# Expert tiles taken block by block, in a scan-plus-mixture-of-experts kernel

### Which function is being tuned?

```python
def step(buf, q_i):                      # buf: the last 64 rows
    ki = concatenate([buf, zeros((B, 1, D))], axis=1)
    alpha = softmax(einsum('bwd,d->bw', q_i[:, None, :] * ki, w2_w) + w2_b[0], axis=1)
    v_i = einsum('bwd,bw->bd', ki, alpha)
    return concatenate([buf[:, 1:, :], v_i[:, None, :]], axis=1), v_i
...
y = tanh(v_local) * feature + feature    # then a layer norm
...
topk_scores, topk_idx = top_k(einsum('bsd,de->bse', x, router_w) + router_b, 2)
topk_gates = softmax(topk_scores, axis=-1)
...
def expert_step(acc, params):
    w1, bb1, w2, bb2, c = params
    h = relu(einsum('bsd,df->bsf', x, w1) + bb1)
    return acc + (einsum('bsf,fd->bsd', h, w2) + bb2) * c[..., None], None
...
x = x + ga * attn(h);  h = layernorm(x) * (1 + cb) + sb;  x = x + gb * ffn(h)
```

### Which lines change?

Chunks become 4, 4, 4, 3 and 1 blocks, in three DRAM regions that are used again (chunks 0 and 2, 1 and 3, 4). After each block, a table gives the tiles that are already full; only the last block of a chunk adds the part-full ones. There are 163 tiles in place of 170, 118 of them spread evenly over scan steps 0 to 11 and 45 one per tick from the last epilogue on. The fills by GpSimd are gone: the sync queue writes zeros over all regions of `xs_dram` and `y_dram` once, ahead of the scan. A tile's result goes to the rows of `y_dram` where its input lies in `xs_dram`, so that one list of slots serves scatter and gather. ScalarE's ReLU of a tile is split over two ticks in the scan. One block is combined beside each of scan steps 4 to 11; blocks 8 to 15 get buffers of their own, in the place of `h_T`, and are combined at the end. The table (17 small VectorE operations for a block, where there were 20 for a chunk) works on one partition.

```diff
-CHUNKS = ((0, 3), (3, 3), (6, 3), (9, 3), (12, 3), (15, 1))
+CHUNKS = ((0, 4), (4, 4), (8, 4), (12, 3), (15, 1))
 NCH = len(CHUNKS)
+REGION_OF = (0, 1, 0, 1, 2)
...
+RTILES = [max(G * nb + 1 for n, (_, nb) in enumerate(CHUNKS) if REGION_OF[n] == r) for r in range(NREG)]
+REGION = [128 * k for k in RTILES]
+SPARE = E - 1
+NROWS = [E * rows + 128 * SPARE for rows in REGION]
+QUOTA = [(1 if blk == CHUNKS[CHUNK_OF[blk]][0] else 8) + (14 if blk in LAST else 0) for blk in range(NBLK)]
+TILE0 = [sum(QUOTA[:blk]) for blk in range(NBLK + 1)]
+NTILES = TILE0[NBLK]
...
-TILE_TICKS = {
-    0: ((1, 2, 10), (2, 2, 10), (3, 2, 11)),
-    1: ((4, 2, 10), (5, 2, 10), (6, 2, 11)),
-    2: ((7, 2, 10), (8, 2, 10), (9, 2, 11)),
-    3: ((10, 2, 14), (11, 2, 14), (12, 2, 3)),
-    4: ((13, 0, 31),),
-    5: ((13, 31, 15),),
-}
-COMBINE = {5: (0, 1), 6: (2,), 8: (3, 4), 9: (5,), 11: (6, 7), 12: (8,), 13: (9, 10, 11, 12, 13, 14)}
-REST = (15,)
-
-TILE_AT = {}
-for _n, _runs in TILE_TICKS.items():
-    _at = [_s * TICKS + _t + _i for _s, _t, _k in _runs for _i in range(_k)]
-    assert len(_at) == NT[_n]
-    for _i, _u in enumerate(_at):
-        assert _u not in TILE_AT
-        TILE_AT[_u] = TILE0[_n] + _i
-TILE_CHUNK = [n for n in range(NCH) for _ in range(NT[n])]
-TAIL_TICKS = max(TILE_AT) - (FINAL + 1) * TICKS + 1
+PER_BLOCK = {0: 9, 1: 8, 2: 11, 3: 12, 4: 8, 5: 8, 6: 11, 7: 12, 8: 8, 9: 8, 10: 11, 11: 12}
+COMBINE = {4: 0, 5: 1, 6: 2, 7: 3, 8: 4, 9: 5, 10: 6, 11: 7}
+OWN = 8
...
+TICK_OF = [s * TICKS + STEP0 + 16 * k // n for s, n in PER_BLOCK.items() for k in range(n)]
+DENSE0 = len(TICK_OF)
+TICK_OF += [FINAL * TICKS + STEP0 + k for k in range(NTILES - DENSE0)]
+TILE_AT = {u: i for i, u in enumerate(TICK_OF)}
...
+HIDDEN_AT = at_stage(2, 2)
+RELU_A_AT = at_stage(3, 3)
+RELU_B_AT = at_stage(4, 3)
+OUTPUT_AT = at_stage(5, 4)
+DONE_AT = at_stage(6, 5)
+STORE_AT = at_stage(7, 6)
...
+ZROWS = 2048
+
+
+def zero_count(r):
+
+    return 16 * ((NROWS[r] + ZROWS - 1) // ZROWS)
...
+    return (5, 8, 9, 12) if s == FINAL else (STEP0 + 8, STEP0 + 14, STEP0 + 15, STEP0 + TB)
...
+        def results(blk, k, g):
+
+            if blk < OWN:
+                return yc[:, blk % 2, k, g, :]
+            return h_T[:, 2 * (blk - OWN) + k, D * g:D * (g + 1)]
...
+            def zero(dram, r, semaphore):
+                for row in range(0, NROWS[r], ZROWS):
+                    k = min(ZROWS, NROWS[r] - row) // 128
+                    sp.dma_start(dram[r][row:row + 128 * k, :].rearrange("(k p) d -> p k d", p=128),
+                                 zeros[:, :].unsqueeze(1).to_broadcast([128, k, D])).then_inc(semaphore[r], 16)
+
+            sp.wait_ge(s_const, 1)
+            for r in (0, 1, 2):
+                zero(xs_dram, r, s_xzero)
+                zero(y_dram, r, s_yzero)
...
+                if i == TILE0[blk]:
+                    sp.wait_ge(s_tabs, blk + 1)
                     for b in range(2):
-                        sp.wait_ge(s_sc[b], 128 * ((blocks - b + 1) // 2))
-                    sp.wait_ge(s_fill, 16 * NCH + 128 * (n + 1))
+                        sp.wait_ge(s_sc[b], 128 * ((blk + 2 - b) // 2))
+                    sp.wait_ge(s_xzero[REGION_OF[CHUNK_OF[blk]]], zero_count(REGION_OF[CHUNK_OF[blk]]))
...
-                sp.dma_start(y_dram[128 * i:128 * (i + 1), :], y_out[:, q, :]).then_inc(s_give[q], 16)
-
-            begun = {u - 3: i for u, i in TILE_AT.items() if i in TILE0}
+                sp.dma_start(tile_rows(y_dram, i), y_out[:, q, :]).then_inc(s_give[q], 16)
...
-            for n_th in range(NCH):
-                row = ROW0[n_th] + E * REGION[n_th]
-                pool.dma_start(xs_dram[row:row + 128, :], zeros[:, :]).then_inc(s_fill, 16)
...
+                b, n = blk % 2, CHUNK_OF[blk]
+                before = [m for m in range(n) if REGION_OF[m] == REGION_OF[n]]
+                if before and blk == CHUNKS[n][0]:
+                    pool.wait_ge(s_xTp, TILE0[CHUNKS[before[-1]][0] + CHUNKS[before[-1]][1]])
+                if blk == CHUNKS[n][0]:
+                    pool.wait_ge(s_xzero[REGION_OF[n]], zero_count(REGION_OF[n]))
...
-            def fill(n_th):
-
-                for e in range(E):
-                    pool.indirect_dma_start(xs_dram, bass.IndirectOffsetOnAxis(fill_at[:, e:e + 1], 0), zeros[:, :],
-                                            None).then_inc(s_fill, 16)
...
-                b, n_th = blk % 2, CHUNK_OF[blk]
-                pool.wait_ge(s_yslot, n_th + 1)
+                b = blk % 2 if blk < OWN else 2 + blk - OWN
+                blk0, nb = CHUNKS[CHUNK_OF[blk]]
                 for q in range(RING):
-                    pool.wait_ge(s_give[q], 16 * ring_uses(TILE0[n_th + 1], q, RING))
-                if blk >= 2:
+                    pool.wait_ge(s_give[q], 16 * ring_uses(TILE0[blk0 + nb], q, RING))
+                if 2 <= blk < OWN:
...
+                if s in COMBINE:
+                    gather(COMBINE[s])
+                rstd_of(2 * blk + 2)
                 scatter(blk - 1)
-                rstd_of(2 * blk + 2)
-                if blk - 1 in LAST:
-                    fill(LAST[blk - 1])
-                for nxt in COMBINE.get(s + 1, ())[0:2]:
-                    gather(nxt)
             rstd_of(2 * NBLK - 1)
             scatter(NBLK - 2, (0,))
             rstd_of(2 * NBLK)
             scatter(NBLK - 2, (1,))
-            fill(NCH - 2)
+            for blk in (8, 9):
+                gather(blk)
             scatter(NBLK - 1)
-            fill(NCH - 1)
-            for blk in COMBINE[FINAL + 1] + REST:
+            for blk in range(10, NBLK):
...
-            def relu(i):
-                e = expert(i)
-                act.wait_ge(s_h1, i + 1 + SEED2)
-                act.wait_ge(s_y, i + 1)
-                for f in range(FC):
+            def relu(i, half):
+                if half == 0:
+                    expert[0] = expert_of(i)
+                    act.wait_ge(s_h1, i + 1 + SEED2)
+                    act.wait_ge(s_y, i + 1)
+                e = expert[0]
+                for f in (0, 1) if half == 0 else (2, 3):
                     m = act.activation(hid[:, i % 2, f, :], ps_h[:, i % 2, 128 * f:128 * (f + 1)], ACT.Relu,
                                        bias=b1_sb[:, e, f:f + 1])
-                m.then_inc(s_hid, 1)
+                if half:
+                    m.then_inc(s_hid, 1)
...
-                ended = LAST.get(blk - 1) if blk else None
+                comb = COMBINE.get(s) if scan else None
+                e_end = epilogue_ticks(s)[3]
 
                 def place(p):
                     if blk is not None and p < 4 * TB:
                         epilogue(p, blk)
-                    if ended is not None and p % 2 == 0 and p // 2 < N_TAB - 1:
-                        table(ended, p // 2)
-                    if p % 2 and p // 32 < len(comb):
-                        combine(p % 32 // 2, comb[p // 32])
+                    if blk and p % 2 == 0 and p // 2 < N_TAB - 1:
+                        table(blk - 1, p // 2)
+                    if comb is not None and p % 2 and P_COMB <= p < P_COMB + 32:
+                        combine((p - P_COMB) // 2, comb)
...
```

More of the change, by code:

```diff
@@ L32 @@
 BY_QUADRANT_KEYS = [(g * GB + b8, k) for b8 in range(GB) for k in range(2) for g in range(G)]
-CHUNKS = ((0, 3), (3, 3), (6, 3), (9, 3), (12, 3), (15, 1))
+CHUNKS = ((0, 4), (4, 4), (8, 4), (12, 3), (15, 1))
 NCH = len(CHUNKS)
+REGION_OF = (0, 1, 0, 1, 2)
+NREG = 3
 LAST = {blk0 + nb - 1: n for n, (blk0, nb) in enumerate(CHUNKS)}
 CHUNK_OF = {blk: n for n, (blk0, nb) in enumerate(CHUNKS) for blk in range(blk0, blk0 + nb)}
[L41 to L44, removed]
-MAXJ = max(G * nb for _, nb in CHUNKS)
[L46 to L52, removed]
+RTILES = [max(G * nb + 1 for n, (_, nb) in enumerate(CHUNKS) if REGION_OF[n] == r) for r in range(NREG)]
[5 more added lines that the diff above has]
+NTILES = TILE0[NBLK]
+TILE_BLK = [blk for blk in range(NBLK) for _ in range(QUOTA[blk])]
+MAXQ = max(QUOTA)
+MAXJ = max(G * nb for _, nb in CHUNKS)
+WORDS = [(q + 7) // 8 for q in QUOTA]
+WORD0 = [sum(WORDS[:blk]) for blk in range(NBLK + 1)]
+NWORDS = WORD0[NBLK]
 RING = 8
-LEAD = 5
 WRING = 4
@@ new lines, with at_stage @@
+COMBINE = {4: 0, 5: 1, 6: 2, 7: 3, 8: 4, 9: 5, 10: 6, 11: 7}
[4 more added lines that the diff above has]
+TILE_AT = {u: i for i, u in enumerate(TICK_OF)}
+assert len(TILE_AT) == NTILES and DENSE0 == TILE0[13]
+def at_stage(sparse, dense):
+    return {u + (dense if i >= DENSE0 else sparse): i for u, i in TILE_AT.items()}
+X_AT = at_stage(1, 1)
@@ new lines @@
+HIDDEN_AT = at_stage(2, 2)
[4 more added lines that the diff above has]
+STORE_AT = at_stage(7, 6)
+READY = {0: 0, 1: 0, **{blk: (blk - 2) * TICKS + 14 for blk in range(2, NBLK)}}
+LOAD_AT, WEIGHTS_AT = {}, {}
+for _i, _u in enumerate(TICK_OF):
+    LOAD_AT.setdefault(max(_u - 6, min(_u - 1, READY[TILE_BLK[_i]])), []).append(_i)
+    WEIGHTS_AT.setdefault(max(_u - 2, min(_u - 1, READY[TILE_BLK[_i]])), []).append(_i)
```

(160 more changed lines are left out.)

130 lines of the change are left out of this document (57 added, 73 removed).

### What does the profiler show before the change?

The page is one execution under the profiler, slowest core; times in us unless marked ns, Lnnn a source line. Parts: engine busy times, 40 slices in busy tenths (PEclk is TensorE's granted clock), DMA queues, the critical chain, the costliest instruction groups (busy, mean ns, idle before and its releaser), DMA issues.

```text
span 1024.3 us, 26663 instructions
## 1 busy us (share of the span) xinstructions
PE 692.6 (68%) x8094; PEld 614.0 (60%) x8094; DVE 653.4 (64%) x3280; ACT 445.0 (43%) x1541; POOL 411.9 (40%) x575
## 2 busy tenths in 40 slices
PE   2227223269697887878796959788797964998860
PEld 2116122158577676767685858667686953898750
DVE  6492555985858686787968586887677675031033
ACT  0332211326363555545372726355564732565440
POOL 6491144722030514533332533351463236742064
PEclk9556655669888888889696979788898996899995
DMA  9940000134141434434343614243463532766552
GB/s 173 141 122 17 0 21 21 38 80 131 38 134 48 127 94 115 115 100 118 80 119 85 169 42 142 67 132 107 111 175 78 137 94 68 218 191 192 152 148 57
DMA packets 116381, 107.39 MB, mean 105 GB/s; under 512 B 15985, under 2 KB 88625, under 8 KB 116242
## 3 DMA queue, kind: packets, MB, share of 16 engines
q1 hardware_dynamic: 104242, 84.30, 33.0%
q0 software_dynamic: 9920, 20.34, 6.7%
q10 hardware_dynamic: 2080, 1.05, 0.3%
HBM read 75.22 MB, written 27.26 MB: 100 GB/s over the span
## 4 chain that ended last, share of the span: by engine, by line
PE 46%; DVE 24%; POOL 7%; SPq 7%; issue 6%; ACT 6%; DMA 3%; ACTq 0%; POOLq 0%; DVEq 0%
PE ps_h L975 14%; PE ps_y L993 10%; PE ps_wide L928 6%; SPq L399 3%; PE ps_y L994 2%; PE ps_wide L950 2%; PE ps_wide L943 2%; POOL yc L630 2%; DVE prod L1439 2%; PE ps_x L968 2%; PE ps_scan L908 2%; POOL x_sb L581 2%; DVE col L1446 2%; ACT hid L757 2%; PE ps_wide L872 1%
## 5 line engine op out<-in xcount | busy, mean ns | idle before, releaser
L975 PE MATMUL ps_h<-x_T,w_cur 128*128 128x128 f32 x1360 | 206.1, 299 | 10.1 <-issue 5.9
L975 PEld LDWEIGHTS ps_h<-x_T,w_cur 128*128 128x128 f32 x1360 | 180.8, 206 | 37.9 <-issue 27.2
L757 ACT ACTIVATE hid<-ps_h,b_sb 128x128 f32<-128x128 f32 x680 | 195.3, 378 | 7.6 <-issue 7.1
L993 PE MATMUL ps_y<-w_sb,hid 128*128 x1360 | 184.2, 279 | 19.0 <-ACT y_out L765 18.3
L993 PEld LDWEIGHTS ps_y<-w_sb,hid 128*128 128x128 f32 x1360 | 166.7, 193 | 24.3 <-issue 24.1
L630 POOL DMA_INDIRECT yc<-y_dram,y_slots x128 | 123.5, 965 | 135.1 <-DMA out_dram<-yc 56.4
L593 POOL TENSOR_TENSOR rstd<-mv,eps_t 128x4 f32<-128x4 f32 x32 | 6.4, 200 | 380.6 <-DVE mv L1164 301.6
L609 POOL DMA_INDIRECT xs_dram<-h_rows,slots x128 | 129.2, 1009 | 46.0 <-issue 43.3
L744 ACT ACTIVATE wgt<-cross 128x1 f32<-128x1 f32 (+3 forms) x192 | 61.9, 322 | 117.7 <-DVE cross L1451 60.3
L1437 DVE SCALAR_TENSOR_TENSOR prod<-wgt,cross 128x1 f32<-128x1 f32 (+3 forms) x192 | 33.1, 172 | 122.0 <-ACT wgt L744 119.5
L968 PE MATMUL ps_x<-ident,xg 128*128 128x128 f32 x170 | 52.0, 306 | 66.6 <-ACT x_T L750 53.1
(11 more groups left out here) (220 smaller groups left out, 1354.7 us busy)
## 6 DMA issues: line engine op xcount, KB each, us to landing
w_cur<-in_L_ffn_W_dram SPq DMA_DIRECT2D x170, 256.0 KB
xg<-xs_dram SPq DMA_DIRECT2D x170, 64.0 KB
y_dram<-y_out SPq DMA_DIRECT2D x170, 64.0 KB
x_sb<-in_L_attn_feature_dram SPq DMA_DIRECT2D x32, 128.0 KB, 10.7
out_dram<-yc SPq DMA_DIRECT2D x64, 64.0 KB
ring_rows<-v_rows SPq DMA_DIRECT2D x48, 64.0 KB
w_sb<-in_L_ffn_W_dram SPq DMA_DIRECT2D x8, 256.0 KB, 4.5
xs_dram<-h_rows,slots POOLq DMA_INDIRECT x128
```

Of the source, the lines that this page charges most:

```text
L757: m = act.activation(hid[:, i % 2, f, :], ps_h[:, i % 2, 128 * f:128 * (f + 1)], ACT.Relu, bias=b1_sb[:, e, f:f + 1])
L975: m = pe.matmul(ps_h[:, i % 2, 128 * f:128 * (f + 1)], w1_cur[:, i % WRING, 128 * f:128 * (f + 1)], x_T[:, i % 2, :], start=True, stop=True)
L993: pe.matmul(ps_y[:, 0:128], hid[:, i % 2, f, :], w2_sb[:, e, f, :], start=(f == 0), stop=False)
```

### What were the times without the change?

| what | before |
| --- | --- |
| time, median of 3 (lowest to highest) | 1029.13 us (1028.4 to 1031.43) |
| profiled execution: its time, its span | 1026.25 us, 1024.3 us |
| TensorE matmul busy | 692.6 us (68%) |
| VectorE busy | 653.4 us (64%) |
| ScalarE busy | 445.0 us (43%) |
| GpSimd busy | 411.9 us (40%) |
| moved by DMA | 107.39 MB, mean 105 GB/s |
| tiles | 170 |

### What did the forecast say?

It took TensorE to limit the tail, scan steps to share TensorE and ScalarE with tiles, and zeros to delay loads: 1029 - 47 (tail) - 15 (scan) + 10 (nine tiles) + 40 (zeros) = 1017 us, range 960 to 1090.

### Did it help?

Slower: a run takes 2.3% more time than it did.

The change made the kernel slower: 1052.76 us, the median of 4 runs (1049.76 to 1056.63), against 1028.77 us before, also the median of 4; the ratio is 1.023 (95% interval 1.0205 to 1.0256). The prediction was 1017 us and faster. The profiled execution of the new kernel is the slowest of its four (1056.63 us), so the two spans lie 30.5 us apart where the medians lie 24.0 us apart.

What follows compares the result with a forecast made beforehand.

Steps and rivals of the forecast that it cites:

- The zeros' wait: Before scan step 0: 43.6 MB of zeros ahead of tile loads on the sync queue, about 40 us of waiting.
- The rate of 280 GB/s: Prologue zero writes: estimated speed, putting 43.6 MB at 156 us, from 70 to 226 us.
- The nine tiles in step 0: First scan step: nine tiles move into it, where there were none, plus 10 us.
- The scan: Scan steps: spread tiles and the halved ReLU free them a little, minus 15 us, called a guess.
- The tail: After the scan: no fills, block 13's tiles beside the last epilogue, own late result buffers; minus 47 us.
- The part ahead of the last 32 gathers: Tail before 880 us: last expert tiles no longer wait for table, scatter and fills; 25 us off.
- The part from the first of these gathers on: End of tail: late blocks' own result buffers stop gathers waiting for stores; 20 to 25 us off.
- The store at 975.33 us: Tail of the kernel before: taken as the last tile store, with the gathers to be shortened behind it.
- The rival that was written down: Zeros at 180 GB/s end at 312 us: about 1108 us, or 1074 us at 210 GB/s; slower given 0.42.

### Why was the prediction wrong?

The main cause of the slowdown is the wait of scan step 0 for the sync engine, which issues 43.6 MB of zeros, 42 pieces of up to 1 MB, before anything that the scan needs. Step 0 took 81.8 us with the zeros ahead of it and 35.7 us when 24 of the 42 pieces were moved behind the first tile loads; the whole kernel fell with that from 1052.76 to 1009.98 us, from 2.3% slower than before to 2.0% faster. The same zeros put into the kernel before cost it 40 us. The forecast had this wait, at nearly its right size; what failed are the gains that were to outweigh it.

The sum was 1029 - 47 (tail) - 15 (scan) + 10 (nine tiles in step 0) + 40 (zeros) = 1017 us. Term by term, on the profiled executions (1024.3 to 1054.8 us):

- The zeros' wait, forecast as 40 us, was 46 us (81.8 - 35.7). The rate of 280 GB/s, an estimate from the tail's traffic, was right: 281 GB/s. The reason given, a tile load that stands behind the zeros, is what TensorE waited for in the changed kernel (49.8 us), but not the only one. The run of the old kernel with zeros shows that even a step without tiles waits, for a semaphore that the sync engine counts up behind the zeros in its program.
- The nine tiles in step 0, forecast as 10 us, cost 6.0 us (35.7 against 29.7 us) with a table and zero pieces beside them; no run has the tiles alone.
- The scan, forecast as 15 us shorter for spread tiles and a halved ReLU, came out 3.9 us longer (612.1 to 616.0 us over steps 1 to 11). This is the step of the prediction that failed outright: it was a guess with no row behind it, and it put the end of a step, where the last tiles drain, at nothing. From the first mix to the coefficients the eleven steps together did get 36 us shorter (440.1 to 404.1 us, with 109 tiles in them in place of 121): steps with 8 tiles took 33.2 us, those with 11 or 12 the 40 us that all took before. But the eleven stretches from there to the next step's first mix got 40 us longer (172.0 to 212.0 us, the median from 15.3 to 18.4 us), because tiles of the last ticks stood on the chain of the next step, for 4.5 us between steps 5 and 6. Packing the tiles of a step into fewer ticks brought these stretches back to 174.4 us and lengthened the steps by more, to 462.2 us; a whole ReLU, which takes a tick off each tile, did not shorten them (213.0 us). In the changed kernel and four forms of it, with the zeros, the ReLU and the order of the tiles varied, steps 1 to 11 took 615 to 637 us, never less than the 612.1 us before.
- The tail, forecast as 47 us shorter, was 32 us shorter. The part ahead of the last 32 gathers had the right size (28 us, forecast 25): TensorE was busy there 12 us less, with 45 tiles in the tail in place of 49, and idle 16 us less; the share of the fills that are gone was not isolated. The part from the first of these gathers on was mis-sized: 4.5 us in place of 20 to 25, since only 5.7 us there were a wait for buffers and 39.5 us were GpSimd issuing the 32 gathers one by one, which the change does not touch. The store at 975.33 us, which the forecast took for the last, was not: tile stores were issued until 990.2 us, beside the gathers.
- The prologue up to step 0, not in the sum, was 6.9 us longer. It was 3 to 6 us longer in the other kernels with zeros as well, and 2.8 us in the one that differs from the changed kernel only in the ticks of its tiles; so some 4 us of the 6.9 come and go between executions, and what made the rest was not isolated.

So 46 + 6 + 4 - 32 + 7 = 31 us. The range of 960 to 1090 us held the time, but the direction hung on the gains, and those were 34 us smaller than I put them (19 us in the scan, 15 us in the tail). The costs were 9 us larger together (59 us in place of 50). The rival that was written down, zeros at 180 or 210 GB/s, did not happen.

The Trainium skill, page "DMA: Bandwidth & Descriptors", section "Queues, rings and completion order", states that each DMA engine consumes the descriptors of one ring in order. The trace hardly tests it: the first tile load was issued at 231.6 us, when the last zero write had been issued (at 229.5 us), and landed 4.3 us later. What bound here was the step before that: the sync engine was still issuing.

What stays open: why the scan's time is so nearly the same for every order of its tiles. The traces show TensorE on the chain in ticks with tiles and VectorE with ScalarE in the others, but no run took one of them away. No run put the zeros on another engine's queue either, so what their bytes alone would cost the first tile load beside a full DMA is not shown.

### What carries over to other kernels?

A large transfer that nobody waits for is not free when it stands ahead of small ones in the program of the same issuing engine: ask at what time that engine must next load, store or count a semaphore, not when the data are needed, and issue the bulk in pieces behind that. A gain in the tail is read from what the last chain consists of: 39.5 us of gather issue do not shrink when the 5.7 us wait beside them goes. A spread of work over ticks has to name where the last piece drains; here it drained into the most serial stretch of the next step.

### What did the runs show of the hardware?

- A 1 MB write from SBUF to DRAM in rows of 512 B held the sync engine for about 3.6 us in a run of such writes, as long as its data took at 281 GB/s; sent singly among the tile loads of the scan it held it for 0.40 to 0.48 us, and a tile store 0.1 us behind one then took 2.5 to 3.4 us in place of some 0.35. The eight 256 KB loads ahead of them took 6.1 us to issue together, a single 64 KB tile load 0.34 us.
- Writes of zeros in 512 B rows ran at 275 to 287 GB/s over 150 us with the DMA share at 0.97 to 1.05, the reads of expert weights in 512 B rows at up to 339 GB/s.
- More than half of the zeros beside the scan hardly slowed it: steps 1 to 11 took 616.0 us with all zeros ahead and 618.0 us with 24 of 42 pieces among the tile loads of steps 0 to 4.
